# Two folded weights kept in pieces of columns, the bound's matmuls ahead of the turning, and the tail's bank ring from 0

### Which function is being tuned?

```python
def _layernorm(x, axis=-1, eps=1e-5):
    m = jnp.mean(x, axis=axis, keepdims=True)
    v = jnp.var(x, axis=axis, keepdims=True)
    return (x - m) / jnp.sqrt(v + eps)

def _L0_attn_ref(x, Wq, Wk, Wv, Wp):          # 16 heads of 64
    q = (x @ Wq).reshape(B, N, H, K)
    k = (x @ Wk).reshape(B, N, H, K)
    v = (x @ Wv).reshape(B, N, H, V)
    scores = jnp.einsum('bnhk,bmhk->bhnm', q, k) * scale
    attn = jax.nn.softmax(scores, axis=-1)
    out = jnp.einsum('bhnm,bmhv->bnhv', attn, v).reshape(B, N, D)
    return x + out @ Wp

def _L0_ffn_ref(x, weight, aux_weight1, aux_weight2, bias):
    h = jnp.einsum('btc,cd->btd', x, weight)
    h = jnp.einsum('btc,cd->btd', h, aux_weight1)
    h = jnp.einsum('btc,cd->btd', h, aux_weight2)
    return jnp.tanh(h + bias)

x = L0_attn_x                                  # (8, 2048, 1024) float32
x = x + _L0_attn_ref(_layernorm(x, axis=-1), L0_attn_Wq, L0_attn_Wk, L0_attn_Wv, L0_attn_Wp)
x = x + _L0_ffn_ref(_layernorm(x, axis=-1), L0_ffn_weight, L0_ffn_aux_weight1, L0_ffn_aux_weight2, L0_ffn_bias)
```

### What does the change do?

W1 (transposed) is stored in two halves of columns and W2 in eight tiles of 128 columns, in DRAM and in bufA and bufB. They are loaded in pieces half as large: one is begun at batch 1 and one at batch 3 of each chunk of pair 0; the first ones no longer go out before pair 0. The second half of W1 is queued once the first product of W1 and W2 has been formed, and these products go over all tiles of the first half first. The loads of the slices for the pair after next are spread over three chunks (5, 6, 7 in pair 0; 1, 2, 3 later), each waiting for the batch before; the bias is loaded in pair 1. Where a bound's step falls on a turning, its matmuls go ahead of it and its eviction behind it. The three output projections begun early in pair 7 are (4,1), (5,0), (5,1) in place of (4,0), (4,1), (5,0). The tail's ring starts at bank 0 in place of the filler bank.

```diff
--- before.py
+++ after.py
@@ -111,6 +111,9 @@
         ao_k = aoT[:].rearrange("p (k n) -> p k n", k=NP)
         A_k = bufA[:].rearrange("p (k n) -> p k n", k=NK)
         B_k = bufB[:].rearrange("p (k n) -> p k n", k=NK)
+
+        A_h = bufA[:].rearrange("p (h k n) -> p h k n", h=2, k=NK)
+        B_e = bufB[:].rearrange("p (e k n) -> p e k n", e=NK, k=NK)
         C_k = bufC[:].rearrange("p (k n) -> p k n", k=NK)
         wsl_k = [[w[:].rearrange("p (k n) -> p k n", k=NK) for w in ws] for ws in wsl]
         v_h = [t[:].rearrange("p (g c) -> p g c", c=VW) for t in v]
@@ -294,43 +297,55 @@
                                     sq[n][:, 128 * t:128 * (t + 1)],
                                     onesb[:], start=own, stop=True, skip_group_check=True)
                 g_mm[(n, p)] = s_te.inc(ins)
-            need(VE, g_mm[(1, p)], g_in.get("gm_read"))
-            g_in["gm"] = bank_free[b] = s_ve.inc(VE.tensor_reduce(
-                gm[:], bank[b][:, GA:GA + 2 * NT].rearrange("p (n t) -> p n t", n=2), AX.X, ALU.max))
+
+            def evict():
+                need(VE, g_mm[(1, p)], g_in.get("gm_read"))
+                g_in["gm"] = bank_free[b] = s_ve.inc(VE.tensor_reduce(
+                    gm[:], bank[b][:, GA:GA + 2 * NT].rearrange("p (n t) -> p n t", n=2), AX.X, ALU.max))
+            return evict
 
         def guard2(p, b, own):
             need(TE, g_in["gm"], const_in, bank_free[b])
             mm = g_in["gm_read"] = s_te.inc(TE.matmul(bank[b][0:2, TA:TA + 128], gm[:], identf[:],
                                                       start=own, stop=True, skip_group_check=True))
-            need(VE, mm, g_in.get("g2_read"))
-            m = g_in["g2"] = s_ve.inc(VE.reduce_max(g2[0:2, :], bank[b][0:2, TA:TA + 128], axis=AX.X))
-            if not own:
-                need(VE, m)
-                m = s_ve.inc(VE.memset(bank[b][:, TA:TA + 128], 0.0))
-            bank_free[b] = m
+
+            def evict():
+                need(VE, mm, g_in.get("g2_read"))
+                m = g_in["g2"] = s_ve.inc(VE.reduce_max(g2[0:2, :], bank[b][0:2, TA:TA + 128], axis=AX.X))
+                if not own:
+                    need(VE, m)
+                    m = s_ve.inc(VE.memset(bank[b][:, TA:TA + 128], 0.0))
+                bank_free[b] = m
+            return evict
 
         def guard3(p, b, own):
             need(TE, g_in["g2"], gp_ones, bank_free[b])
             mm = g_in["g2_read"] = s_te.inc(TE.matmul(bank[b][:, GA:GA + 1], sixteenth[0:2, :], g2[0:2, :],
                                                       start=own, stop=True, skip_group_check=True))
-            need(VE, mm, exp_done.get(p - 2))
-            cb_in[p] = bank_free[b] = s_ve.inc(VE.tensor_copy(cb[p % 2][:], bank[b][:, GA:GA + 1]))
+
+            def evict():
+                need(VE, mm, exp_done.get(p - 2))
+                cb_in[p] = bank_free[b] = s_ve.inc(VE.tensor_copy(cb[p % 2][:], bank[b][:, GA:GA + 1]))
+            return evict
 
 
         fold = {"w12": [], "w123": {}}
 
         def unit_w12(e, ch):
             b = next_bank()
+            assert A_in[(ch, 3)] and B_in[e | 1]
             for k in range(NK):
-                need(TE, A_in[k // 2], B_in[k // 2])
-                ins = TE.matmul(bank[b], B_k[:, k, 128 * e:128 * (e + 1)],
-                                A_k[:, k, 512 * ch:512 * (ch + 1)], start=(k == 0), stop=(k == NK - 1))
+                need(TE, A_in[(ch, k // 2)], B_in[e | 1])
+                ins = TE.matmul(bank[b], B_e[:, e, k, :], A_h[:, ch, k, :], start=(k == 0), stop=(k == NK - 1))
                 if k < NK - 1:
                     yield 1
             fold["w12_mm"] = s_te.inc(ins)
             need(VE, fold["w12_mm"])
             fold["w12_in"] = bank_free[b] = s_ve.inc(
                 VE.tensor_copy(C_k[:, e, 512 * ch:512 * (ch + 1)], bank[b]))
+            if (e, ch) == (0, 0):
+                for i in range(4):
+                    quarters.append(lambda t, i=i: load_half_quarter(1, i, [fold["w12_mm"], t]))
             if (e, ch) == (NK - 1, 1):
                 fold["w3_in"] = []
                 for i in range(4):
@@ -719,13 +734,13 @@
         values = v_mms(0, 3, b)
         for _ in range(8):
             next(values)
-        guard1(0, next_bank(), True)
+        guard1(0, next_bank(), True)()
         for t in range(BATCH):
             emit_qk(t)
-        guard2(0, next_bank(), True)
+        guard2(0, next_bank(), True)()
         for _ in range(8):
             next(values)
-        guard3(0, next_bank(), True)
+        guard3(0, next_bank(), True)()
         run(values)
         evict_v(0, 3, b, VE, s_ve)
         for g in range(3):
@@ -733,15 +748,24 @@
         need(GP, x_in[NT - 1])
         for n in (0, 2):
             w_in[(n, 1)] = load_slice(n, 1)
-        A_in, B_in = [], []
+        A_in, B_in = {}, {}
+
+        def load_half_quarter(ch, i, after):
+
+            need(GP, *after)
+            c0 = 4096 * ch + 1024 * i
+            A_in[(ch, i)] = d_A[i].inc(GP.dma_start(bufA[:, c0:c0 + 1024], big_d["w1t"][:, c0:c0 + 1024]))
+
+        def load_columns(e, after):
+
+            need(GP, *after)
+            B_in[e] = d_B[e // 2].inc(GP.dma_start(bufB[:, 1024 * e:1024 * (e + 1)],
+                                                   big_d["w2"][:, 1024 * e:1024 * (e + 1)]))
+
         for i in range(4):
-            for got, dst, sems, wn in ((A_in, bufA, d_A, "w1t"), (B_in, bufB, d_B, "w2")):
-                if i == 0:
-                    got.append(load_quarter(dst, sems, wn, i, []))
-                else:
-                    quarters.append(lambda t, got=got, dst=dst, sems=sems, wn=wn, i=i: got.append(
-                        load_quarter(dst, sems, wn, i, [t])))
-        bias_in = d_b.inc(GP.dma_start(biasb[:], bias_d.partition_broadcast(128)))
+            quarters.append(lambda t, i=i: load_half_quarter(0, i, [t]))
+        for e in range(NK):
+            quarters.append(lambda t, e=e: load_columns(e, [t]))
 
 
 
@@ -774,7 +798,7 @@
 
         folds = deque()
         for j in range(16):
-            folds.append(lambda j=j: unit_w12(j // 2, j % 2))
+            folds.append(lambda j=j: unit_w12(j % NK, j // NK))
         for j in range(16):
             folds.append(lambda j=j: unit_w123(j // 2, j % 2))
         N_FOLD = [8, 4, 4, 4, 4, 4, 4]
@@ -784,7 +808,7 @@
             if p > 0:
                 units.append(unit_v(p, 3))
             if p + 1 == NP:
-                for t, fh in ((4, 0), (4, 1), (5, 0)):
+                for t, fh in ((4, 1), (5, 0), (5, 1)):
                     units.append(unit_wp_early(t, fh))
                 return
             mine = [folds.popleft() for _ in range(N_FOLD[p])]
@@ -834,12 +858,14 @@
                     for t in range(6):
                         reload(t)
                         emit_base(t)
-            if (c, step) == (1, 0) and p + 2 < NP:
-                for n in (1, 0, 2):
-                    need(GP, proj_mm[(n, p)])
-                    w_in[(n, p + 2)] = load_slice(n, p + 2)
-            if quarters and step % 2 and (step == 1 or p == 0):
-                quarters.popleft()(pv_mm[t0 - 1])
+            if (p, c, step) == (1, 3, 0):
+                bias_in = d_b.inc(GP.dma_start(biasb[:], bias_d.partition_broadcast(128)))
+            if (step == 0 and c in ((5, 6, 7) if p == 0 else (1, 2, 3))) and p + 2 < NP:
+                n = (1, 0, 2)[(c - 1) % 4]
+                need(GP, proj_mm[(n, p)], pv_mm.get(t0 - 1))
+                w_in[(n, p + 2)] = load_slice(n, p + 2)
+            if quarters and (step == 1 or (p == 0 and step == 3)):
+                quarters.popleft()(pv_mm.get(t0 - 1))
             for t in range(t0, t0 + BATCH):
                 emit_exp(t)
             while late:
@@ -854,12 +880,13 @@
                 emit_pv(t)
             prev = (p, c - 1) if c else (p - 1, NCQ - 1)
             guard = (late_guards if p == NP - 2 else guards).get((c, step))
+            evict = guard(p + 1, PV0, False) if guard and p + 1 < NP else None
             if step in (1, 2) and prev[0] >= 0:
                 turn_half(*prev, step - 1)
                 if step == 2 and p == NP - 1 and c:
                     push_chunk(c - 1)
-            if guard and p + 1 < NP:
-                guard(p + 1, PV0, False)
+            if evict:
+                evict()
             if step == NU // BATCH - 1:
                 emit_norm(p, c)
             while soon:
@@ -873,7 +900,7 @@
             late.pop(0)()
         stage["tail"] = True
         ring["banks"] = list(range(8))
-        ring["i"] = FL0
+        ring["i"] = 0
         for _ in range(2):
             run(units.popleft())
         turn_last(NP - 1, NCQ - 1, next_bank())
@@ -906,6 +933,12 @@
     return np.ascontiguousarray(w.reshape(NK, 128, -1).transpose(1, 0, 2).reshape(128, -1))
 
 
+def _columns(w, parts):
+
+    w = np.asarray(w, dtype=np.float32)
+    return np.ascontiguousarray(w.reshape(NK, 128, parts, -1).transpose(1, 2, 0, 3).reshape(128, -1))
+
+
```

(4 more changed lines are left out.)

### What did one profiled run look like?

How to read it: one execution, slowest core, us unless ns; L and a number is a source line. 1 busy time by engine, 2 the same in 40 slices (tenths; PEclk the granted TensorE clock), 3 DMA queues, 4 the chain that set the end, 5 groups by cost and what they waited for, 6 DMA issues and landing times.

```text
span 697.4 us, 22351 instructions; the slowest of 8 cores (692.7 to 697.4 us)
## 1 busy us (share of the span) xinstructions
PE 651.5 (93%) x9076; PEld 435.4 (62%) x9190; DVE 286.1 (41%) x750; ACT 596.4 (86%) x604; POOL 125.1 (18%) x163
## 2 busy tenths in 40 slices
PE   4799889999999999999999999999999999899997
PEld 4566666667666766676667666766667666444443
DVE  4753323333334333433333333333433354666554
ACT  3567979999999999999999999999999999443544
POOL 8641100000000001000000000003000022566654
PEclk9999999999999999999999999999999999999999
DMA  8965920111010006410111010032330000344333
GB/s 240 295 98 94 156 50 2 17 17 17 3 17 2 3 2 105 80 18 1 18 17 18 2 17 2 3 92 93 61 63 2 3 1 4 122 150 151 122 121 122
DMA packets 13492, 41.91 MB, mean 60 GB/s; under 512 B 1616, under 2 KB 2000, under 8 KB 13392
## 3 DMA queue, kind: packets, MB, share of 16 engines
q0 software_dynamic: 5904, 15.21, 13.8%
q1 hardware_dynamic: 7200, 25.17, 10.6%
q10 hardware_dynamic: 288, 0.10, 0.1%
HBM read 46.76 MB, written 8.39 MB: 79 GB/s over the span
## 4 chain that ended last, share of the span: by engine, by line
PE 89%; issue 4%; DMA 2%; DVE 1%; ACT 1%; POOL 1%; SPq 0%; DVEq 0%; ACTq 0%; POOLq 0%
PE sc L374 19%; PE pv L400 18%; PE fl L219 14%; PE fl L257 8%; PE sc L580 5%; PE fl L326 4%; PE fl L345 4%; PE sc L478 4%; PE fl L478 4%; DMA aoT<-x 2%; PE sc L219 2%; PE fl L580 1%; PE pv L425 1%; PE pv L580 1%; PE pv L293 1%
## 5 line engine op out<-in xcount | busy, mean ns | idle before, releaser
L386 ACT ACTIVATE P<-sc,cb 128x1024 bf16<-128x1024 f32 x512 | 523.6, 1126 | 17.3 <-PE sc L374 14.7
L400 PEld LDWEIGHTS pv<-v,P 128*128 128x128 bf16 x4096 | 157.1, 98 | 46.5 <-issue 0.2
L400 PE MATMUL pv<-v,P 128*128 128x65 bf16 x4096 | 167.0, 193 | 0.0
L374 PE MATMUL sc<-qT,kT 64*128 64x256 bf16 x2048 | 157.5, 272 | 4.2 <-ACT P L386 2.5
L374 PEld LDWEIGHTS sc<-qT,kT 64*128 64x128 bf16 x2048 | 78.7, 94 | 29.2 <-issue 6.9
L428 DVE CAST aoT<-pv 128x128 bf16<-128x128 f32 x126 | 36.0, 286 | 77.3 <-PE pv L425 75.8
L257 PE MATMUL fl<-wv,S 128*128 128x128 bf16 x960 | 64.2, 220 | 0.0
L591 ACT ACTIVATE S<-S 128x512 f32<-128x512 f32 x30 | 18.9, 631 | 51.7 <-DVE S L587 51.7
L257 PEld LDWEIGHTS fl<-wv,S 128*128 128x128 bf16 x960 | 54.2, 98 | 12.3 <-issue 12.1
L219 PE MATMUL fl<-S,wq 128*128 128x512 bf16 x196 | 51.7, 380 | 4.7 <-issue 4.7
L219 PE MATMUL fl<-S,wk 128*128 128x512 bf16 x175 | 46.2, 380 | 4.1 <-issue 4.0
(11 more groups left out here) (138 smaller groups left out, 620.7 us busy)
## 6 DMA issues: line engine op xcount, KB each, us to landing
xs<-x SPq DMA_DIRECT2D x22, 512.0 KB, 5.9
out<-S SPq DMA_DIRECT2D x15, 512.0 KB, 2.9
aoT<-x SPq DMA_DIRECT2D x8, 512.0 KB, 10.4
wk<-wqkv POOLq DMA_DIRECT2D x8, 256.0 KB, 8.1
wq<-wqkv POOLq DMA_DIRECT2D x8, 256.0 KB, 6.0
wv<-wqkv POOLq DMA_DIRECT2D x8, 256.0 KB, 4.7
bufA<-w1t POOLq DMA_DIRECT2D x4, 512.0 KB, 10.0
bufB<-w POOLq DMA_DIRECT2D x4, 512.0 KB, 11.0
```

Of the source, the lines that this page charges most:

```text
L374: ins = TE.matmul(sc[s][:, 512 * h + QC * i:512 * h + QC * (i + 1)], kT[p % 2][64 * h:64 * (h + 1), 128 * m:128 * (m + 1)], qT[p % 2][64 * ...
L386: exp_in[t] = s_se.inc(SE.activation(P[t % NPB][:], sc[s][:], AF.Exp, bias=cb[p % 2][:], scale=0.125))
L400: ins = TE.matmul(bank[PV0][:, col:col + 65], P[t % NPB][:, off:off + 128], v[p % 2][:, VW * (2 * m + h):VW * (2 * m + h) + 65], start=(u ...
```

### How long did it take before?

| what | value |
|---|---|
| time, median of 3 runs | 697.9 us (697.02 to 698.15) |
| the profiled execution: its time, and its span on the slowest core (6) | 698.99 us, 697.4 us |
| spans of cores 0 to 7 | 695.6, 693.8, 695.1, 692.7, 693.6, 694.1, 697.4, 693.6 us |
| granted TensorE clock, core 6 and core 5, whole span | 0.995, 1.000 |
| granted TensorE clock, core 6, 80 to 100 us | 0.91 |
| TensorE, ScalarE busy (core 6) | 651.5 us (93%), 596.4 us (86%) |
| core 5, 76 to 98 us: ScalarE busy; mean busy share of the DMA engines | 19.43 of 22 us; 0.72 |
| core 5, 98 to 131 us: ScalarE busy; mean busy share of the DMA engines | 32.02 of 33 us; 0.01 |
| core 5, 196 to 262 us: TensorE, ScalarE busy | 66.00, 64.95 of 66 us |
| core 6, 620 to 640 us (tail): TensorE, ScalarE busy | 19.89, 8.86 of 20 us |

### What happened to the run time?

New time over old: 0.9898, so faster.

The changed kernel takes 691.44 us (median of 4, 690.98 to 692.06) against 697.79 us for the kernel before (median of 4): a ratio of 0.9898, 95% interval 0.9885 to 0.9911, so 6.4 us faster. Some executions, whatever the kernel, have cores at a lower clock and take several per cent longer; all times and ratios here are of the others. The spans of cores 0 to 7 in the profiled execution (692.06 us) are 688.9, 688.1, 688.4, 689.4, 688.3, 687.3, 690.3 and 688.4 us; the slowest is core 6 again.

The account below looks back on a forecast made before the run. ScalarE and TensorE were taken as nearly gapless in attention, TensorE alone setting the pace behind it. Gains of 2.0 + 1.0 + 0.7 + 1.3 = 5.0 us, plus 0.9 for the slowest core, took 697.9 to 692.0 us, range 689.5 to 695.5.

Parts of the forecast that it names:

- The loads: Pair 0, weight traffic: halving what is asked for and holding back slices removes TensorE's stops; 2.0 us gained.
- The second wait: Pair 0: TensorE's stop after the 1.78 us one, put down to ScalarE; 0.81 us, on the slowest core 2.18 us.
- The bound: Where a pair's bound (number its exponentials are taken from) meets a turning (output transposition): two 0.54 us waits vanish, 1.0 us.
- The early output projections: End of attention: a whole product replaces the single matmul behind a 0.94 us wait; ScalarE's last exponentials allow perhaps 0.7 us.
- The tail's ring of banks from 0: Start of the tail: its first unit no longer waits 1.35 us for the filler bank; 1.3 us gained.
- The slowest core: Pair 0: its second stop is longer, so it may win some 1 to 2 us more; 0.9 us added.
- The strongest way to the other side: Traffic until about 125 us, under the folding's matmuls: TensorE idles 3 to 5 us, loses clock; 699.5 us; chance of slower 0.05.

### Why was the prediction right?

The forecast was 692.0 us and the kernel took 691.44. **The main cause** of the 6.4 us is that TensorE no longer stops in the first pair of heads, where the DMA engines stood full with weight loads and the fetch of TensorE's next instructions came late. With the new loads alone the kernel became 0.48% faster (3.4 us); the rest comes from waits taken out of the end of pair 6 and of the step into the tail: with these parts alone it became 0.41% faster (2.9 us).

- **The loads, forecast at 2.0 us.** The median core gained 2.67 us and the slowest core of before 5.5 us. The forecast took the stops from the trace and inferred from their time that the traffic causes them. That was right: extra loads in a stretch where TensorE never idled, raising the share of the DMA engines from 0.08 to 0.99, gave it 5.3 us of idle time in 50 us on the slowest core, in three stops with no wait shown, and the kernel took 697.3 us. There the packet of instructions that TensorE needed began at most 2.0 us before a stop or only within it, and without the extra loads 3.8 to 7.7 us ahead. The size was low: the forecast saw 2.2 us of lost ScalarE time between 76 and 98 us on core 5 and counted 2.0, while that core's way from the start of pair 0 into pair 1 became 2.8 us shorter.
- **The second wait, read as one on ScalarE (0.81 and 2.18 us).** The number was right and the reason was not: on every core the exponential named had ended 0.4 to 1.0 us before TensorE went on, and like the first stop this one ended 1.4 to 1.7 us behind the end of a packet of instructions. Both went for the same cause.
- **What in the loads wins.** The forecast named two things, half as much asked for at a time, and the projection weights (slices) of the pair after next held back. The second did it alone, the first nearly. With the two big weights in row quarters of twice the size, as before, and only the slices of the pair after next spread and held back, the kernel took 691.8 us, and the part of the span around pair 0 was 111.8 us long beside 112.0 in the changed kernel and 114.7 before. With the smaller pieces and the slices issued in one go, the median core was as quick, but one core stopped for 1.32 us behind the burst and another for 0.50 us, and the time was 692.8 us. (These two runs have one time each; the order between them rests on the stops.) In the kernel before, the slices had come twice: three at 64 to 65 us, 8 us into pair 0, and two of pair 3 at 80.5 to 81 us, as soon as their buffers were free, just as the queue was full.
- **The bound, forecast at 1.0 us.** Its matmuls no longer wait for the copy of a turned chunk. Pair 6 is 1.28 us shorter: both waits of 0.54 us are gone, and 0.2 us more came with them.
- **The early output projections, shifted by one half tile, forecast at 0.7 us.** With them alone put back, the last part of the span (end of attention and tail) was 0.41 us longer, although the wait of 0.94 us was back. Part of the rest is the wait for ScalarE's last exponential, which the forecast allowed for: the last products with the values wait 0.30 us for it in the changed kernel and do not where the 0.94 us are back.
- **The tail's ring of banks from 0, forecast at 1.3 us.** The end of attention and the tail are 2.03 us shorter; less the 0.41 of the shifted projections, 1.6 us are left for it. It was not run alone, but two runs with the new loads and the old projections differ only in it and in the bound, whose gain lies ahead of this part: there it went from 159.23 to 157.75 us, 1.5 us shorter, near the wait of 1.35 us that fell away.
- **The slowest core, forecast at 0.9 us on top.** The gain in time exceeds that of the median core's stretches (5.9 us) by 0.5 us. The core that was longest had lost 5.5 us in pair 0, some 1.3 us of it (an estimate) to a granted clock of 0.50 for 3.4 us behind its second stop, and loses it no more. What makes a core the longest now is that its pair 0 begins 2 to 3 us later; the two cores that begin latest are those whose clock stood at 0.50 for 3.4 us at 27 to 32 us, ahead of everything that the change touches. Whether the clock delays them was not tested.
- **How near the sum came** is in part luck: the loads, the bound and the ring gave 0.7, 0.3 and 0.3 us more than forecast, the shifted projections and the slowest core 0.3 and 0.4 us less.
- **The strongest way to the other side**, pieces landing late under the matmuls that fold the feed-forward weights, or the stop moving there, did not come: up to 131 us no core stops for more than 0.2 us. On core 5 the pieces land 3.6 to 4.9 us after their issue at a DMA share of about 0.5, where the bigger ones issued from 67 to 80 us took 10 to 12.5 us in the full queue. The time named for it, 699.5 us, was more than its own numbers give: 692.0 and 3 to 5 us of idle time make 695 to 697, and a fall of the clock like core 6's cost some 1.3 us.

### What carries over to other kernels?

Traffic that no instruction waits for can still cost time: where an engine stops with no wait shown, look at the share of the DMA engines just ahead of it, in windows of a few microseconds, for a long stretch's mean hides a burst. Loads for far later work are to be held back by a wait on the work's progress, not only on their buffer, for a queue that runs ahead piles up at the start; that alone, without smaller pieces, brought the whole gain here, with a stop of under 0.4 us left on three cores. Where a wait is put down to an engine, look when that engine's instruction ended: if it was well before the wait did, the cause is another. A single matmul, or the last filler unit, in front of a switch of banks makes its eviction visible: let a longer unit stand there, or go on in a bank that has long been free.

### What did the runs show of the hardware?

- TensorE stops between two matmuls of one group, with nothing awaited, when the DMA engines are full: 0.7 to 2.5 us in pair 0 with the loads as before (shares of 0.90 to 1.05 from 76 to 90 us), up to 3.03 us under traffic put in on purpose. With the loads of the change, at 0.40 to 0.51 in that stretch, no core had one. A mean can hide a burst: the core that stopped for 1.32 us had a mean of 0.53 from 76 to 90 us, and 1.00 in the two windows of 4 us in front of its stop.
- The instruction queue of the page moved 75 packets and 1.23 MB, 16 KB each; TensorE has 9190 matmuls and as many weight loads, about 245 for a packet. In the kernel before, core 5's stop ran from 81.9 to 83.65 us, and the one instruction packet near it began at 81.26 and ended at 82.17 us. Its DMA view from 81 to 84 us:

```profile
q0 software_dynamic: 145, 0.53, 104.6%
q8 instruction: 1, 0.02, 1.9%
```

- Each of 33 stops over 0.4 us, in all the runs, ended 1.2 to 1.6 us behind the end of such a packet. Under the added traffic the packet itself took about as long as without it (0.9 to 1.2 us); what changed is that it began late.
- The Trainium skill, page "Runtime: NRT & Kernel Launch", section "Instruction fetch mechanics", says that the sequencer fetches its program in blocks of 16 KiB through a DMA queue of its own while it executes, and that the cost of a block's boundary is mostly hidden. The packets' size agrees, and so does the quiet stretch of the changed kernel (share 0.08, no idle time in 50 us). It is not always hidden where the DMA engines have no gaps: at a share of 0.99 it was 1.06, 1.06 and 3.03 us on one core.
- A missing record looks like a stop. On the two cores of a run whose trace has 9076 matmuls in place of 9190, TensorE seems idle for 0.35 us without a wait in pair 0, in the kernel before at a share of 0.06 (core 0, 95.07 us) and in the changed one at 0.70 (core 2, 90.84 us). The weight loads' records are whole, and show that nothing stopped.
- What is not shown: when a packet was asked for is in no record, so that it queues behind the load packets is inferred from its late start, and from the stops that come and go with the share. Nor is it shown why cores differ so much at the same traffic (no stop above 0.3 us on core 5, 5.2 us of them on core 6).
